# Roots of the tile-by-tile layer norms as one power on GpSimd

## The edit

For the three norms that follow tile by tile, GpSimd computes each group of roots with two instructions: the constant is added to the variance, and the sum is raised elementwise to the power in a third row of `rstd`, which one memset fills with -0.5 at the start of the program. GpSimd now also computes the roots of tiles 14 and 15, as a third group; VectorE signals that their statistics are there, writes the normed tiles 8 to 13, and waits for the third group. The power's own semaphore increment takes the place of a memset that signalled. The plain norms keep their chain on VectorE, in a function of its own.

```diff
-    rstd = sb("rstd", [P, 4, TILES])
+    rstd = sb("rstd", [P, 5, TILES])
...
-    def roots(eng, link, lo, hi, between=lambda: None):
-
-        var, r, e1, e2 = (rstd[:, i, lo:hi] for i in range(4))
-
-        def then(ins):
-            between()
-            link(ins)
-
-        then(eng.tensor_scalar(var, mv[:, lo:hi, 1], EPS, None, ALU.add))
-        then(eng.tensor_scalar(r.bitcast(U32), var.bitcast(U32), -0.5, RSQRT_BITS, ALU.mult, ALU.add))
+    def roots(link, lo, hi):
+
+        var, r, power = (rstd[:, i, lo:hi] for i in range(3))
+        link(nc.gpsimd.tensor_scalar(var, mv[:, lo:hi, 1], EPS, None, ALU.add))
+        return nc.gpsimd.tensor_tensor(r, var, power, ALU.pow)
+
+    def newton(link, lo, hi):
+
+        var, r, e1, e2 = (rstd[:, i, lo:hi] for i in (0, 1, 3, 4))
+        link(nc.vector.tensor_scalar(var, mv[:, lo:hi, 1], EPS, None, ALU.add))
+        link(nc.vector.tensor_scalar(r.bitcast(U32), var.bitcast(U32), -0.5, RSQRT_BITS, ALU.mult, ALU.add))
         for _ in range(NEWTON):
-
-            if eng is nc.vector:
-                then(eng.scalar_tensor_tensor(out=e1, in0=r, scalar=-0.5, in1=r, op0=ALU.mult, op1=ALU.mult))
-                then(eng.tensor_tensor(e2, e1, var, ALU.mult))
-                then(eng.scalar_tensor_tensor(out=r, in0=e2, scalar=1.5, in1=r, op0=ALU.add, op1=ALU.mult))
-                continue
-            then(eng.tensor_tensor(e1, r, r, ALU.mult))
-            then(eng.tensor_tensor(e2, e1, var, ALU.mult))
-            then(eng.tensor_scalar(e1, e2, -0.5, 1.5, ALU.mult, ALU.add))
-            then(eng.tensor_tensor(r, r, e1, ALU.mult))
+            link(nc.vector.scalar_tensor_tensor(out=e1, in0=r, scalar=-0.5, in1=r, op0=ALU.mult, op1=ALU.mult))
+            link(nc.vector.tensor_tensor(e2, e1, var, ALU.mult))
+            link(nc.vector.scalar_tensor_tensor(out=r, in0=e2, scalar=1.5, in1=r, op0=ALU.add, op1=ALU.mult))
...
         def pool(e):
+            link = chains["pool"]
+            if before is None:
+                link(nc.gpsimd.memset(rstd[:, 2, :], -0.5))
             if turn is not None:
-                for i, (lo, hi) in enumerate(((0, 8), (8, AHEAD))):
-                    e.wait_ge(s_agg, turn * AHEAD + hi)
-                    roots(nc.gpsimd, chains["pool"], lo, hi)
-                    nc.gpsimd.memset(rstd[:, 2, lo:lo + 1], 0.0).then_inc(s_scale, 1)
+                for lo, hi in ((0, 8), (8, AHEAD)):
+                    e.wait_ge(s_agg, agg_base + hi)
+                    roots(link, lo, hi).then_inc(s_scale, 1)
+                e.wait_ge(s_agg, agg_base + AHEAD + 1)
+                roots(link, AHEAD, TILES).then_inc(s_scale, 1)
...
             if turn is not None:
                 link(statistics(TILES - 1, TILES))
-                link(aggregates(AHEAD, TILES))
-                v.wait_ge(s_scale, 2 * turn + 2)
-                left = iter(range(8, AHEAD))
-
-                def norm_one():
-                    t = next(left, None)
-                    if t is not None:
-                        normed(t, t + 1)
-                roots(nc.vector, link, AHEAD, TILES, norm_one)
+                aggregates(AHEAD, TILES).then_inc(s_agg, 1)
+                v.wait_ge(s_scale, scale_base + 2)
+                normed(8, AHEAD)
+                v.wait_ge(s_scale, scale_base + 3)
                 normed(AHEAD, TILES)
                 return
...
             link(aggregates(0, TILES))
-            roots(nc.vector, link, 0, TILES)
+            newton(link, 0, TILES)
             normed(0, TILES)
```

More of the change, by code:

```diff
@@ L163, in _program @@
     s_stats, s_agg, s_scale = sem("ln_stats"), sem("ln_agg"), sem("ln_scale")
+    ln_counts = dict(agg=0, scale=0)
     def statistics(lo, hi):
@@ L202, in layer_norm @@
         turn = None if before in (None, "moe") else len(followed)
+        agg_base, scale_base = ln_counts["agg"], ln_counts["scale"]
+        if turn is not None:
+            ln_counts["agg"] += AHEAD + 1
+            ln_counts["scale"] += 3
         def normed(lo, hi):
@@ L211, in normed_ahead @@
             if t >= 12:
-                v.wait_ge(s_scale, 2 * turn + 1)
+                v.wait_ge(s_scale, scale_base + 1)
                 normed(2 * (t - 12), 2 * (t - 11))
```

## The program it belongs to

```python
def _layernorm(x, axis=-1, eps=1e-05):
    m = jnp.mean(x, axis=axis, keepdims=True)
    v = jnp.var(x, axis=axis, keepdims=True)
    return (x - m) / jnp.sqrt(v + eps)

x = x + 0.5 * _L0_ffn_ref(_layernorm(x, axis=-1), ...)   # mixture of experts
x = x + _L0_attn_ref(_layernorm(x, axis=-1), ...)        # linear attention
x = x + 0.5 * _L0_ffn_ref(_layernorm(x, axis=-1), ...)   # mixture of experts
x = x + 0.5 * _L1_ffn_ref(_layernorm(x, axis=-1), ...)   # head mixer
x = x + _L1_attn_ref(_layernorm(x, axis=-1), ...)        # softmax attention
x = x + 0.5 * _L1_ffn_ref(_layernorm(x, axis=-1), ...)   # head mixer
```

## The kernel as it stood

| | before |
|---|---|
| time, median of 3 runs | 1402.69 us |
| the profiled execution's own time | 1401.44 us |
| its span in the trace | 1399.6 us |
| PE busy | 1265.8 us, 90% |
| DVE busy | 1043.6 us, 75% |
| ACT busy | 704.0 us, 50% |
| POOL busy | 224.2 us, 16% |
| chain that ended last | PE 77%, DVE 12%, issue 3%, ACT 3%, DMA 2%, POOL 2% |

### Profiler output for the unedited kernel

The page is one execution under the profiler, slowest core; times in us unless marked ns, Lnnn a source line. Parts: engine busy times, 40 slices in busy tenths (PEclk is TensorE's granted clock), DMA queues, the critical chain, the costliest instruction groups (busy, mean ns, idle before and its releaser), DMA issues.

```text
span 1399.6 us, 32314 instructions
## 1 busy us (share of the span) xinstructions
PE 1265.8 (90%) x13816; PEld 659.5 (47%) x13816; DVE 1043.6 (75%) x2258; ACT 704.0 (50%) x929; POOL 224.2 (16%) x340
## 2 busy tenths in 40 slices
PE   4999889979998589598999999999999999999967
PEld 3444578754447345263444434444344444443353
DVE  6555651663656668699999999999889999996074
ACT  2222011232220323635777777777677777777822
POOL 0341020015110237452000000000000000000012
PEclk9999999989999789699999999999999999999988
DMA  9589145042974002721000030000400000000011
GB/s 318 203 323 386 54 149 221 1 124 66 390 324 143 1 2 90 170 36 20 14 3 13 14 58 14 6 10 13 58 14 2 14 13 14 14 2 2 19 44 61
DMA packets 48783, 119.80 MB, mean 86 GB/s; under 512 B 12444, under 2 KB 41214, under 8 KB 44286
## 3 DMA queue, kind: packets, MB, share of 16 engines
q1 hardware_dynamic: 47108, 112.55, 24.3%
q0 software_dynamic: 1536, 5.24, 1.3%
HBM read 103.92 MB, written 13.65 MB: 84 GB/s over the span
## 4 chain that ended last, share of the span: by engine, by line
PE 77%; DVE 12%; issue 3%; ACT 3%; DMA 2%; POOL 2%; SPq 0%; DVEq 0%; ACTq 0%; POOLq 0%
PE psum L1353 16%; PE psum L1416 15%; PE psum L1392 15%; PE psum L444 5%; PE psum L559 5%; PE psum L460 3%; DVE area L1611 3%; PE psum L504 3%; PE psum L526 2%; PE psum L1025 2%; PE psum L843 2%; ACT area L1538 1%; DVE xn L206 1%; PE psum L430 1%; PE psum L265 1%
## 5 line engine op out<-in xcount | busy, mean ns | idle before, releaser
L1611 DVE TENSOR_REDUCE area<-psum 128x1 f32<-128x512 f32 x1024 | 645.7, 685 | 54.5 <-PE psum L1353 42.8
L1538 ACT ACTIVATE area<-psum 128x1024 f32<-128x1024 f32 x512 | 497.3, 1022 | 177.1 <-PE psum L1392 176.0
L1353 PE MATMUL psum<-area 96*32 96x512 bf16 (+1 forms) x3856 | 374.2, 383 | 20.9 <-DVE area L1611 8.6
L1392 PE MATMUL psum<-area 99*32 99x512 bf16 x4096 | 318.3, 381 | 2.7 <-ACT area L1538 2.7
L1416 PE MATMUL psum<-area 128*32 128x512 f32 x2048 | 266.2, 593 | 1.1 <-issue 1.1
L1353 PEld LDWEIGHTS psum<-area 96*32 96x32 bf16 (+1 forms) x3856 | 112.7, 96 | 186.5 <-issue 66.9
L1392 PEld LDWEIGHTS psum<-area 99*32 99x32 bf16 x4096 | 112.2, 97 | 166.3 <-issue 72.3
L1734 POOL TENSOR_TENSOR area<-area 128x16 f32<-128x16 f32 x16 | 3.5, 216 | 603.8 <-DVE area L1632 603.8
L254 ACT COPY xnT<-psum 128x512 f32<-128x512 f32 x48 | 27.8, 586 | 140.2 <-PE psum L265 139.7
L1416 PEld LDWEIGHTS psum<-area 128*32 128x32 f32 x2048 | 65.1, 110 | 59.1 <-issue 12.4
L444 PE MATMUL psum<-xnT,area 128*128 128x512 f32 (+1 forms) x192 | 86.0, 597 | 0.4 <-ACT area L578 0.4
(11 more groups left out here) (230 smaller groups left out, 1336.1 us busy)
## 6 DMA issues: line engine op xcount, KB each, us to landing
area<-in_expert_rows SPq DMA_DIRECT2D x32, 2176.0 KB, 10.0
area<-q_parts SPq DMA_DIRECT2D x96, 64.0 KB, 2.3
area<-k_parts SPq DMA_DIRECT2D x24, 256.0 KB, 8.7
dispatch_table<-xn SPq DMA_DIRECT2D x2, 2048.0 KB, 8.6
area<-in_L_ffn_switch_w SPq DMA_DIRECT2D x16, 256.0 KB, 4.2
k_parts<-area SPq DMA_DIRECT2D x8, 384.0 KB, 3.3
q_parts<-area SPq DMA_DIRECT2D x6, 384.0 KB, 13.1
x_res<-in_L_attn_x SPq DMA_DIRECT2D x4, 512.0 KB, 5.7
```

Source lines behind the costliest of these rows:

```text
L1353: ins = nc.tensor.matmul(bank[5 + (b + j) % 3][r:r + width, :], QS[b][0:STACK, h, qt * P + r:qt * P + r + width], KS[keys % 2][0:STACK, h, ...
L1392: ins = nc.tensor.matmul(bank[h][r:r + VW, :], KS[g % 2][0:STACK_M, h, kt * P + r:kt * P + r + VW], QS[b][0:STACK_M, h, :], start=True, st ...
L1538: nc.scalar.activation(PT[kt % 4][:, 2 * pair:2 * pair + 2, :], psum[:, 2 * pair * 512:(2 * pair + 2) * 512].rearrange("p (h n) -> p h n", ...
L1611: nc.vector.tensor_reduce(mx[r][:, j // 4, j % 4:j % 4 + 1], bank[5 + (r + j) % 3], AX_X, ALU.max).then_inc(s["mxd"], 1)
```

## Expected

The prediction took TensorE to wait for normed tiles and VectorE for GpSimd's roots at three norms. It summed 1402.7 - 12.3 (three times 4.1) - 0.95 + 1 = 1390.5 us, range 1387.5 to 1397.5.

## On the chip

Change in run time: -0.8%.

The changed kernel took 1391.03 us (median of 4 runs, 1389.38 to 1392.27) beside 1402.55 us before (4 runs): 11.5 us less, ratio 0.992 with a 95% interval of 0.9903 to 0.9938. The profiled execution took 1392.27 us, with a span of 1390.5 us. It was the slowest of its four, and its own difference to the profiled one of before is 9.1 us of span.

A forecast was written before the change was run, and what follows sets the result against it.

The forecast's parts named there:

- Where the kernel is bound at the change: At the three tile-by-tile norms TensorE waits for normed tiles and VectorE for GpSimd's roots, losing 9.3 us together.
- The power's price: GpSimd's power in the three norms, estimated at 0.8 us, four times a multiply of 0.2 us; no row prices it.
- the gain per norm: In each of three norms the last normed tile was to end 4.1 us earlier, 12.3 us in all.
- The strongest rival: A power computed element by element in some 5 us ends each norm 3.4 us later, about 1414 us; chance of slower 0.10.
- The transposes, the copies and the next layer follow the last normed tile directly: Behind each of three norms, the following work was to gain the same 4.1 us as the last normed tile.
- About 1 us for constants and weights wanted sooner: Some 1 us taken off the gain because the next layer's constants and weights are now wanted sooner.
- The first roots of the last norm: In the last norm alone, the 0.95 us wait for the first eight roots was to go.
- 1350.5 + 2X: End of the last normed tile for power length X, two following each other on GpSimd; break-even near X = 3.3 us.
- The sum: The whole kernel: 1402.7 - 12.3 - 0.95 + 1 = 1390.5 us; chance of faster 0.83.

## Review

### Why the prediction held, and where a term was off

**The main cause.** The change saves waiting at three layer norms. VectorE used to wait 3.1 us in each for GpSimd's chain of 14 dependent small operations; the same roots as an add and a power let it resume 2.44 us sooner. And with the last pair's roots on GpSimd, VectorE writes eight normed tiles in 2.67 us instead of 4.07 us. The last normed tile thus ends 3.84 us sooner in each norm. With another 1.06 us from the first roots of the last norm, 11.5 us in all reach the work behind the norms, and the kernel went from 1402.55 to 1391.03 us. With only the two groups as powers the norms were 8.5 us shorter in all and the kernel took 5.2 us less than before (4.1 us in a second set of runs); with only the last pair as a power they were 2.7 us shorter and the kernel took 2.2 us less; with every power computed twice it took 4.2 us more than the changed kernel. The length of the power of tiles 8 to 13 is therefore on the path, and the powers for tiles 0 to 13 carry most of the gain. By their timelines the two halves (8.5 and 2.7 us) make up nearly the whole 11.5 us. Their measured times (5.2 or 4.1 us, and 2.2 us) add up to less, mostly in the kernel with the groups alone; two profiles of it differ where TensorE's granted clock differs, but why its times lie that high isn't settled.

**Where the kernel is bound at the change: right.** The prediction had VectorE waiting for GpSimd and TensorE for VectorE. The wait for roots went from 9.3 us over the three norms to 1.9 us.

**The power's price: undersized.** The prediction estimated it at 0.8 us, four times a plain operation of 0.2 us. It took 1.36 us for 6 columns, 1.67 us for 8 and 0.83 us for 2. VectorE was therefore not met just in time but waited another 0.64 us, and the gain per norm was 3.84 us where 4.1 had been forecast: 0.8 us over three norms. The strongest rival, a power of some 5 us that would have made the kernel slower, is out by the same rows.

**"The transposes, the copies and the next layer follow the last normed tile directly": wrong for two of the three.** As VectorE now writes eight tiles in a row, the 16 transposes come in a row too, and how fast they go hangs on TensorE's granted clock. VectorE's row takes 2.67 us. The 16 transposes took 3.72 us in layer 3 (clock 0.54 while they ran), 3.47 us in layer 5 (0.66) and 2.81 us in layer 6 (1.00). So in layers 3 and 5 they queued, and the last copy ended 2.13 and 1.89 us behind the last normed tile, where it had been 1.47 us. In layer 6 it ended 1.22 us behind, and nothing queued. Of 3.84 us, layer 3 got 3.18 and layer 5 got 3.43; layer 6, whose next work is VectorE's own, got all and would have with a queue as well: in a second profile its transposes took 3.48 us (0.65). The timeline of the changed kernel in layer 5 shows the queue behind VectorE, which was done at 514.93, and the last line the same transposes in layer 6:

```profile
510.48 0.32 POOL L179 TENSOR_SCALAR rstd<-mv 128x6 f32<-128x6 f32 x1 [7.04 <-DVE mv L278]
...
512.26 2.67 DVE L205 TENSOR_SCALAR xn<-x_res,mv,rstd 128x256 f32<-128x256 f32 x8 [0.63 <-POOL rstd L180]
...
512.73 3.47 PE L263 MATMUL psum<-ident_sb,xn 128*128 128x128 f32 x16 [1.22 <-DVE xn L205]
...
516.24 0.58 ACT L252 COPY xnT<-psum 128x512 f32<-128x512 f32 x1 [0.27 <-PE psum L263]
516.97 2.90 PE L1299 MATMUL psum<-xnT,area 128*128 128x512 f32 x3 [0.77 <-ACT xnT L252]
...
1345.33 2.81 PE L263 MATMUL psum<-ident_sb,xn 128*128 128x128 f32 x16 [1.23 <-DVE xn L205]
```

**About 1 us for constants and weights wanted sooner: right in size by luck, wrong in cause.** The prediction took 1 us off its gain for this. Nothing of the kind shows: the matmuls of layer 3 start right behind the transposes (at 288.46, without idle time). The 1.1 us (0.66 + 0.41) went to the transposes and copies above.

**What the prediction left out: TensorE's clock behind the norm.** In the chain of waits the 64 matmuls that come first in layer 3, before and then after, read:

```profile
290.38 9.00 PE psum L430 x64
```

```profile
288.67 7.18 PE psum L428 x64
```

They take 1.8 us less, since the clock was 0.61 from 290 to 295 us before and is 1.00 there after. Later in layer 3 it dips (0.72 from 300 to 305 us, where it was 1.00 before), and the 8 and 40 matmuls there take 1.97 and 17.88 us instead of 1.09 and 17.17, 1.6 us more. The two nearly cancel, in a second profile of the changed kernel as well. So from the norm of layer 3 to that of layer 5 the gain is 3.4 us, near the 3.18 us of the last copy. The prediction had neither of the two.

**The first roots of the last norm: right.** 0.95 us of wait was forecast to go, and the stretch got 1.06 us shorter; in the kernel with only the last pair as a power it stood at 8.45 us, as before (8.42 us).

**The end of the last normed tile as "1350.5 + 2X" for a power of length X: wrong in this range.** It took two powers of one length to be on the path, but that of the last pair is shorter (0.83 us) and nobody waits for it. Doubling every power moved the last normed tile by 1.3 us, about one power of six columns (1.32 us), since the pair's powers, even doubled, hide behind six normed tiles (2.03 us). The forecast itself, 0.8 us or less per power, did not rest on it.

**The sum: right, in part by luck.** Forecast 12.3 + 0.95 - 1 = 12.2 us less; read off the trace 3.18 + 3.43 + 3.84 + 1.06 = 11.5 us; measured 11.5 us. The undersized power (0.8 us) is nearly the whole of the difference, and the queue of transposes happened to cost what had been set aside for something else.

### What to carry to other kernels

A chain of tiny dependent operations costs by their number and hardly by their size: here 14 operations of 0.2 us each, for 6 columns as for 8, followed each other every 0.28 us and took 4.1 us, and two in their place took 1.8 us. Look for one operation that does the whole chain even where it is several times dearer than a plain one, but only where somebody waits for it. When the stage ahead gets faster, ask what follows it one by one (here transposes and copies, at the clock that TensorE has after its wait) and credit the gain only up to where that begins to queue; and where run-to-run differences are as large as the effect, add up the change from the stretches it touches before trusting a median.

### What the runs showed of the hardware

- GpSimd's elementwise power on 128 partitions took 0.83, 1.36 and 1.67 us for 2, 6 and 8 columns, which is about 0.57 us plus 0.13 to 0.16 us a column. Plain operations took 0.20 us for 6 and for 8 columns alike. With only the last pair as a power it took 0.74 us.
- The Trainium skill, "GPSIMD Engine Reference", section "Elementwise — side-by-side cycle accounting", puts a plain two-input operation at about 2.6 cycles per element on each core, beside a cost per instruction. That 0.20 us holds for 6 and 8 columns agrees with a cost per instruction that outweighs the elements at this size.
- Dependent plain operations on GpSimd follow each other every 0.28 us on average (1349.52 to 1352.87 for twelve), though each is busy for 0.20 us.
- TensorE's clock is granted at full speed or at half, and where it drops behind a pause differs from run to run: the same 40 matmuls took 17.17 or 19.19 us in two profiles of one kernel, at 1.00 and 0.83 of the clock (300 to 320 us), that is, at 2.4 GHz throughout or partly at 1.2 GHz.
- The same 16 transposes in a row took 3.82 us at a granted clock of 0.50 (behind a wait of 3.65 us, with only the last pair as a power), and in the changed kernel, each time behind a wait of 1.2 us, 3.72 us at 0.54, 3.47 us at 0.66 and 2.81 us at 1.00.
- The Trainium skill, "TensorE: Matmul & The Clock Gate", section "What's actually happening", says that the clock follows how busy the engine has been of late and that the point where it changes varies between runs. The profiles here agree: one kernel's stretches differ by 1 to 3 us from profile to profile where the granted clock differs; what would pin the dip was not tried.
